# A rebuilt interference stage: operands split ahead, all matrices resident, GpSimd left out

## The chip, the cores and the metric

The kernel runs on one core of a Trainium2 chip. The time is the device time of one execution in microseconds (us). Its engines are TensorE (PE, with its weight loads PEld), VectorE (DVE), ScalarE (ACT), GpSimd (POOL) and SyncE (SP); each works through its own instructions in order and waits on semaphores for the others.

## The reference

A recommendation tower, 1024 rows, all float32. Every product of matrices is written as three products of reduced-precision parts: an operand is split into a high part (rounded to the type fp32r) and a low part (the rest), and hi x hi + hi x lo + lo x hi is added up.

```python
sr, si = enc_r(r_x), enc_i(r_x)                 # two encoders: 2048 -> 2048 -> 4 states x 512
attn_r, attn_i = attention(sr, si)              # per row, over the 4 states, then Wo_r, Wo_i
R = attn_r @ int_Wr[n].T - attn_i @ int_Wi[n].T # per state n: 512 x 512
I = attn_r @ int_Wi[n].T + attn_i @ int_Wr[n].T
f = cos(phase_i - phase_j) * strength           # for all pairs of states, per feature
sup_r, sup_i = sum_ij f * R_j, sum_ij f * I_j
sup = sup / norm(sup)                           # over 512 features, both parts
amp = sqrt((sup_r Mr - sup_i Mi)^2 + (sup_r Mi + sup_i Mr)^2)
y = mlp(concat(gelu(layernorm(amp @ post_W)), r_x))
```

The cosine is taken without angles: each (R, I) is divided by its length, and the cosine of a pair is the product of two unit vectors. Where both lengths vanish it has to be 1, which the "zero" terms add.

## The kernel before

Five stages follow each other: the encoders, the attention, the output projection, the interference, and the top. Between stages there is a barrier. This change touches the last three. Rows are worked on in `ROW_TILES` = 8 tiles of 128; a tile has `NB` = 4 x 128 columns, one 128 for each state. `DK` = 4 pieces of 128 make up the 512 features, `KH` = 2 pieces are half of them, and `EH` = 256 features are half of the results.

**Output projection** (`output_projection_phase`). For each tile and part c (real, imaginary), TensorE makes four banks of 12 matmuls each (L1024). Its operand `o` is loaded by SP (L966) and split on VectorE (L992, L994). ScalarE adds the bias (L1042) and stores the float32 result to `attn_scratch` (L1045). Meanwhile the first half of the state matrices is fetched by GpSimd's own DMAs, rounded by ScalarE and completed by GpSimd (`InterferenceWeights`, L882 to L900).

**Interference** (`interference_phase`). It runs in 16 units: all 8 tiles for the first 256 features, then all 8 again for the other 256, with the second half of the matrices loaded over the first between them. A unit of the program:

- SP loads the tile's attention in four pieces to `a_stage` (L1170), ScalarE rounds each (L1360), GpSimd subtracts to get the low part (L1241). Both passes over the tiles do this again.
- TensorE makes 96 matmuls into one of two sets of banks, real part first (L1323). The matrix is held as [-Wi, Wr, Wi] per piece, so that one 512-column product gives the real and imaginary result of 256 features.
- ScalarE copies the banks to `ri` and squares them (L1371, L1375). GpSimd adds the squares (L1247). ScalarE takes the reciprocal root and its square (L1382, L1385), VectorE and ScalarE do a Newton step on it (L1447, L1389, L1465), ScalarE makes the zero terms (L1392).
- VectorE: unit vectors (L1468), products of the pairs (L1474), their sum (L1479), plus the zero terms that GpSimd added up by pairs (L1257, L1481); the weights f (L1488, L1493); weighted sum (L1499, L1503, L1507) into `sup`, which SP stores (L1176).

In the last two units the first four tiles of `sup` are already fetched back, normalised and turned (L1425 to L1523), beside the end of VectorE's last unit, and the measurement matrices Mr, Mi are split on ScalarE and GpSimd (L1295).

**Top** (`top_phase`). The other four tiles are normalised, turned and split between the first products (L1673, L1689, L1741 to L1751, L1849, L1856), followed by the layers.

The order of the work is written out by hand: each engine's list and its semaphores are the only planner.

Of the kernel before, what the change touches and what calls it, by code (L numbers as in the profile page):

```python
# [14 lines left out]
P = 128  # L15
# [844 lines left out]
KH = DK // 2  # L860


class InterferenceWeights:


    def __init__(self, ctx, nc):

        self.parts = [ctx.enter_context(nc.sbuf_tensor(f"int_{part}", [P, N, DK, 3, EH], F32R))
                      for part in ("hi", "lo")]

        self.stage = ctx.enter_context(nc.sbuf_tensor("int_stage", [P, 2, KH, 2, EH], F32))
        self.matrix_stage = self.stage[:].rearrange("p j k m e -> p (j k m e)")
        self.rounded = ctx.enter_context(nc.semaphore("int_rounded"))

        self.loaded = [[ctx.enter_context(nc.semaphore(f"int_loaded{half}{kh}")) for kh in range(2)]
                       for half in range(2)]
        self.split = [ctx.enter_context(nc.semaphore(f"int_split{kh}")) for kh in range(2)]

    def load(self, eng, source, half, n, kh):
        if half or n:  # L880
            eng.wait_ge(self.split[kh], N * half + n)
        eng.dma_start(self.stage[:, kh, :, :, :].rearrange("p k m e -> p (k m e)"),  # L882
                      source[half, n, :, kh * KH * D:(kh + 1) * KH * D]).then_inc(self.loaded[half][kh], 16)

    def round(self, act, half, n):

        for kh in range(2):
            hi = self.parts[0][:, n, KH * kh:KH * (kh + 1), :, :]
            act.wait_ge(self.loaded[half][kh], 16 * (n + 1))
            act.activation(hi[:, :, 1:3, :], self.stage[:, kh, :, :, :], ACT.Copy)  # L890
            act.activation(hi[:, :, 0, :], self.stage[:, kh, :, 1, :], ACT.Copy, scale=-1.0) \
                .then_inc(self.rounded, 1)

    def low(self, eng, half, n, kh):

        hi, lo = (x[:, n, KH * kh:KH * (kh + 1), :, :] for x in self.parts)
        eng.wait_ge(self.rounded, 2 * (N * half + n) + kh + 1)
        eng.tensor_tensor(lo[:, :, 1:3, :], self.stage[:, kh, :, :, :], hi[:, :, 1:3, :].bitcast(F32),
                          ALU.subtract)
        eng.tensor_tensor(lo[:, :, 0, :], hi[:, :, 2, :].bitcast(F32), self.stage[:, kh, :, 1, :],  # L900
                          ALU.subtract).then_inc(self.split[kh], 1)


class MeasurementInputs:


# [6 lines left out]
    def __init__(self, ctx, nc, int_w):  # L913
        flat = [x[:].rearrange("p n k m e -> p (n k m e)") for x in int_w.parts]
        at = self.PLACES * DK * D
        self.wts = [x[:, 0:at].rearrange("p (w k e) -> p w k e", w=self.PLACES, k=DK) for x in flat]
        self.sup_t = [x[:, at:at + 2 * DK * HALF].rearrange("p (c k x) -> p c k x", c=2, k=DK)
                      for x in flat]
        self.ident = ctx.enter_context(nc.sbuf_tensor("m_ident", [P, P], F32))
        self.eps = ctx.enter_context(nc.sbuf_tensor("m_eps", [P, 1], F32))  # L920


def output_projection_phase(nc, t, scr, int_w):

    with ExitStack() as ctx:
# [9 lines left out]
        attn_sb = sb("attn_sb", [P, 2 * DK, NB])  # L938
        wo_stage = attn_sb[:].rearrange("p (c k) x -> p c k x", c=2)
# [4 lines left out]
        wo_loaded = [sem(f"wo_loaded{c}") for c in range(2)]  # L944
        wo_rounded = sem("wo_rounded")
        wo_split = sem("wo_split")
        o_loaded = [sem(f"o_loaded{c}") for c in range(2)]
# [3 lines left out]
        bank_read = sem("wo_bank_read")  # L951
        attn_stored = [sem(f"attn_stored{c}") for c in range(2)]

        block = ctx.enter_context(nc.Block())
        FILLS = 2 * DK

        @block.sync
        def _(sp):
            sp.dma_start(wo_bias[:], t["wo_bias"]).then_inc(bias_loaded, 16)

            def load(tile, c, first=False):
                if not first:
# [7 lines left out]
            for c in range(2):  # L970
                sp.dma_start(wo_stage[:, c, :, :].rearrange("p k e -> p (k e)"), t["wo"][c]) \
                    .then_inc(wo_loaded[c], 16)
                load(0, c, first=True)
            with sp.Fori(1, ROW_TILES) as tile:
                for c in range(2):
                    load(tile, c)

        @block.gpsimd
        def _(pool):
            pool.wait_ge(o_split, 1)  # L980
            for kh in range(2):
                int_w.load(pool, t["int_w"], 0, 0, kh)
            for n in range(N):
                for kh in range(2):
                    int_w.low(pool, 0, n, kh)
                    if n + 1 < N:
                        int_w.load(pool, t["int_w"], 0, n + 1, kh)

        @block.vector
        def _(dve):  # L990
            def split(stage, parts, rounded, done, count):
                dve.tensor_copy(parts[0], stage).then_inc(rounded, 1)  # L992
                dve.wait_ge(rounded, count)
                dve.tensor_tensor(parts[1], stage, parts[0].bitcast(F32), ALU.subtract).then_inc(done, 1)  # L994


            dve.sem_inc(bank_full, FILLS)
            def split_o(tile, c):
                dve.wait_ge(o_loaded[c], 32 * (tile + 1))

                dve.wait_ge(bank_full, FILLS * tile + DK * (c + 1))
                split(o_stage[:, c, :, :], [x[:, c, :, :] for x in o], o_rounded, o_split,
                      2 * tile + c + 1)

            for c in range(2):
                dve.wait_ge(wo_loaded[c], 16)
                split(wo_stage[:, c, :, :], [w[:, c, :, :] for w in wts], wo_rounded, wo_split, c + 1)
                split_o(0, c)
            with dve.Fori(1, ROW_TILES) as tile:
                for c in range(2):  # L1010
                    split_o(tile, c)

        @block.tensor
        def _(pe):
            with pe.Fori(0, ROW_TILES) as tile:
                for c in range(2):
                    pe.wait_ge(wo_split, c + 1)
                    pe.wait_ge(o_split, 2 * tile + c + 1)
                    for et in range(DK):
                        pe.wait_ge(bank_read, FILLS * tile + DK * c + et + 1)  # L1020
                        n = 0
                        for k in range(DK):
                            for wp, op in PARTS:
                                last = pe.matmul(banks[:, DK * c + et, :],  # L1024
                                                 wts[wp][:, c, k, et * P:(et + 1) * P], o[op][:, c, k, :],
                                                 start=n == 0, stop=n == 3 * DK - 1)
                                n += 1
# [3 lines left out]
        def _(act):  # L1031
            act.sem_inc(bank_read, FILLS)
            for c in range(2):
                act.sem_inc(attn_stored[c], 16)
            act.wait_ge(bias_loaded, 16)

            def project(tile, c):
                act.wait_ge(attn_stored[c], 16 * (tile + 1))
                for et in range(DK):
                    x = DK * c + et  # L1040
                    act.wait_ge(bank_full, FILLS * (tile + 1) + x + 1)
                    act.activation(attn_sb[:, x, :], banks[:, x, :], ACT.Identity,  # L1042
                                   bias=wo_bias[:, c, et:et + 1]).then_inc(bank_read, 1)
                act.wait_ge(bank_read, FILLS * (tile + 1) + DK * (c + 1))
                act.dma_start(scr["attn"][tile, c].rearrange("k p x -> p k x"),  # L1045
                              attn_sb[:, DK * c:DK * (c + 1), :]).then_inc(attn_stored[c], 16)

            for n in range(N):
                for c in range(2):
                    project(n, c)  # L1050
                int_w.round(act, 0, n)
            with act.Fori(N, ROW_TILES) as tile:
                for c in range(2):
                    project(tile, c)
            for c in range(2):
                act.wait_ge(attn_stored[c], 16 * (ROW_TILES + 1))
# [5 lines left out]
def interference_phase(nc, t, scr, strength, int_w, meas):  # L1062

    with ExitStack() as ctx:
# [3 lines left out]
        def sem(name):  # L1079
            return ctx.enter_context(nc.semaphore(name))  # L1080

        a_stage = sb("a_stage", [P, 2, KH, NB])
        a = [sb("a_hi", [P, 2, DK, NB], F32R), sb("a_lo", [P, 2, DK, NB], F32R)]
        ri = sb("ri", [P, 2, N, 2, EH])
# [5 lines left out]
        zero = newton.rearrange("p (n e) -> p n e", n=N)  # L1090
# [4 lines left out]
        zeros = sb("pair_zeros", [P, len(PAIRS), EH])  # L1095
        f = zeros[:, 0:N, :]
        sup = sb("sup", [P, 2, 2, EH])
        s_tile = sb("s_tile", [P, 2, N, N])


        EARLY = ROW_TILES // 2
        m_stage = [int_w.matrix_stage, a_stage[:].rearrange("p j k x -> p (j k x)")]
        early = [x[:, i * 2 * D:(i + 1) * 2 * D].rearrange("p (c e) -> p c e", c=2)
                 for x in (int_w.matrix_stage, ri[:, 0, :, :, :].rearrange("p n c e -> p (n c e)"))
                 for i in range(2)]
# [918 lines left out]
```

## Time and profile before

| | |
|---|---|
| Three runs | 3283.43, 3279.58, 3282.34 us (median 3282.34) |
| Profiled execution, its span | 3283.2 us |
| Mean granted clock of TensorE | 0.950 |
| Busy share of the span | PE 91%, PEld 74%, DVE 43%, ACT 29%, POOL 40% |
| Output projection (first to last matmul) | 2296.9 to 2473.6 us |
| Interference (first matmul to last `sup`) | 2486.6 to 3092.7 us |
| Top (first product to last read) | 3097.6 to 3281.5 us |

The chain that ended last holds only the top stage (5% TensorE, 1% VectorE of the span), because the trace's chain stops at the barrier; stages before it are read by themselves. Durations of TensorE matmuls overlap: what counts is the distance from start to start.

### The profile page before, as it was taken

Reading aid. Unit: us, or ns where it says so; the run is one execution under the profiler, and the core shown is the slowest. Engines: PE = TensorE matmul, PEld = TensorE weight load, DVE = VectorE, ACT = ScalarE, POOL = GpSimd, SP = SyncE. Lnnn points to the kernel's source line nnn. Section 1 sums busy time; section 2 is a strip of 40 time slices with the busy share of each in tenths; the row PEclk is TensorE's granted clock in tenths of the full one; section 3 lists DMA queues with packets and bytes.
Section 4 is the critical chain, followed back from the end, with each engine's and each line's share of the span. In section 5 each row is a group of like instructions: output and inputs, shape, how many; then the busy total and the mean of one; then the engine's idle time right before and its main releaser. Section 6 shows DMA issues by size and latency. Waiting matters only on the chain. (4 is left out here: it accounts for less than half of the span.)

```text
span 3283.2 us, 35299 instructions
## 1 busy us (share of the span) xinstructions
PE 2975.1 (91%) x13136; PEld 2439.9 (74%) x13136; DVE 1403.7 (43%) x1133; ACT 951.9 (29%) x1188; POOL 1307.9 (40%) x766
## 2 busy tenths in 40 slices
PE   8999999999999999996999999997997765777397
PEld 6888887888888888885888888886886653565275
DVE  4333365433221030002333333333333997999725
ACT  2000011101121020002555565554323333333323
POOL 5555556555445454445100000000305676776300
PEclk9999999999999999998999999998999886888698
DMA  5222235323454252224011111102863222222100
GB/s 177 74 73 73 68 121 176 115 73 126 148 173 147 74 170 74 73 73 142 21 32 51 51 51 51 51 26 74 239 173 103 70 65 94 66 80 80 64 20 32
DMA packets 157266, 299.17 MB, mean 91 GB/s; under 512 B 14369, under 2 KB 51233, under 8 KB 155810
## 3 DMA queue, kind: packets, MB, share of 16 engines
q1 hardware_dynamic: 132194, 225.07, 22.8%
q10 hardware_dynamic: 22848, 69.21, 5.4%
q0 software_dynamic: 2176, 4.26, 0.5%
q8 instruction: 28, 0.46, 0.1%
q14 instruction: 20, 0.16, 0.0%
HBM read 208.32 MB, written 90.18 MB: 91 GB/s over the span
## 5 line engine op out<-in xcount | busy, mean ns | idle before, releaser
L217 PE MATMUL ps<-mov_hi,w_hi 128*128 128x512 f32 x2176 | 674.7, 391 | 19.1 <-DVE mov_lo L351 11.9
L217 PE MATMUL ps<-mov_hi,w_lo 128*128 128x512 f32 x2176 | 672.0, 390 | 0.0
L217 PE MATMUL ps<-mov_lo,w_hi 128*128 128x512 f32 x2176 | 671.7, 390 | 0.0
L193 POOL TENSOR_TENSOR w_hi<-w_stage,zeros 128x512 fp32r<-128x512 f32 x272 | 383.2, 1409 | 665.8 <-PE ps L217 507.6
L217 PEld LDWEIGHTS ps<-mov_hi,w_hi 128*128 128x128 f32 x2176 | 409.1, 188 | 109.2 <-issue 12.3
L217 PEld LDWEIGHTS ps<-mov_hi,w_lo 128*128 128x128 f32 x2176 | 409.7, 188 | 85.3
L217 PEld LDWEIGHTS ps<-mov_lo,w_hi 128*128 128x128 f32 x2176 | 409.5, 188 | 85.3
L196 POOL TENSOR_TENSOR w_lo<-w_stage,w_hi 128x512 fp32r<-128x512 f32 x272 | 425.0, 1562 | 21.3
L267 ACT ACTIVATE out_sb<-ps,bias_cols 128x1024 f32<-128x1024 f32 x68 | 76.0, 1118 | 1088.9 <-PE ps L217 1088.9
L1323 PE MATMUL ri_banks<-int_hi,a_hi 128*128 128x512 f32 x512 | 223.3, 436 | 158.1 <-POOL a_lo L1241 124.4
L882 POOL DMA_DIRECT2D int_stage<-in_int_w x8 | 5.9, 739 | 728.0 <-DVE o_lo L994 726.2
L1323 PEld LDWEIGHTS ri_banks<-int_hi,a_hi 128*128 128x128 f32 x512 | 104.6, 204 | 200.2 <-POOL a_lo L1241 138.3
L795 DVE TENSOR_TENSOR masked<-ps_x,same_row 128x1024 f32<-128x1024 f32 x64 | 78.4, 1224 | 335.5 <-PE ps_x L635 335.5
L1323 PE MATMUL ri_banks<-int_lo,a_hi 128*128 128x512 f32 x512 | 216.0, 422 | 0.0
L1323 PE MATMUL ri_banks<-int_hi,a_lo 128*128 128x512 f32 x512 | 215.0, 420 | 0.0
L365 DVE TENSOR_TENSOR dev<-out_sb,shift 128x1024 f32<-128x1024 f32 x30 | 39.3, 1309 | 402.3 <-ACT out_sb L267 402.3
L713 ACT ACTIVATE k_both<-banks,qk_bias 64x512 f32<-64x512 f32 x256 | 174.8, 683 | 71.1 <-PE banks L608 68.4
L1241 POOL TENSOR_TENSOR a_lo<-a_stage,a_hi 128x1024 fp32r<-128x1024 f32 x64 | 190.4, 2994 | 11.1 <-ACT a_hi L1360 11.0
L1257 POOL TENSOR_TENSOR pair_zeros<-ri_squares 128x768 f32<-128x768 f32 (+2 forms) x48 | 124.5, 2619 | 148.1 <-ACT ri_squares L1392 148.1
L781 DVE CAST sr_hi<-sr_stage 128x512 fp32r<-128x512 f32 x32 | 11.6, 424 | 342.4 <-DMA sr_stage<-u_scratch 342.4
L351 DVE TENSOR_TENSOR mov_lo<-load_sb,mov_hi 128x1024 fp32r<-128x1024 f32 x48 | 76.1, 1616 | 166.7 <-ACT mov_hi L302 166.4
L608 PE MATMUL banks<-sr_hi,qkv_hi 128*128 128x512 f32 x256 | 105.3, 412 | 29.6 <-DVE qkv_lo L770 21.8
(231 smaller groups left out, 4856.6 us busy)
## 6 DMA issues: line engine op xcount, KB each, us to landing
w_stage<-in_w_enc SPq DMA_DIRECT2D x272, 256.0 KB, 2.9
u_scratch<-out_sb ACTq DMA_DIRECT2D x68, 512.0 KB, 2.6
a_stage<-attn_scratch SPq DMA_DIRECT2D x64, 512.0 KB, 3.6
load_sb<-u_scratch SPq DMA_DIRECT2D x32, 512.0 KB, 5.1
h_scratch<-load_sb ACTq DMA_DIRECT2D x32, 512.0 KB, 4.9
load_sb<-h_scratch SPq DMA_DIRECT2D x32, 512.0 KB, 4.6
o_scratch<-o_sb SPq DMA_DIRECT2D x64, 256.0 KB, 2.0
o_stage<-o_scratch SPq DMA_DIRECT2D x32, 512.0 KB, 6.5
```

The source lines that it names most:

```text
L193: pool.tensor_tensor(w[0][:, q, :], w_stage[:, q, :], zeros[:], ALU.add) \
L196: pool.tensor_tensor(w[1][:, q, :], w_stage[:, q, :], w[0][:, q, :].bitcast(F32), ALU.subtract).then_inc(w_split, 1)
L217: last = pe.matmul(ps[:, j, half * HALF:(half + 1) * HALF], w[wp][:, q, kk * P:(kk + 1) * P], mov[mp][:, k, half * HALF:(half + 1) * HALF] ...
L267: act.activation(out_sb[:, j, :], ps[:, j, :], ACT.Identity, bias=bias[:, bass.ds(tile, 1)]).then_inc(tile_out, 1)
L351: dve.tensor_tensor(mov[1][:, k, :], load_sb[:, k % PLACES, :], mov[0][:, k, :].bitcast(F32), ALU.subtract) \
L365: dve.tensor_tensor(dev[:], out_sb[:, j, :], shift[:], ALU.subtract).then_inc(centred, 1)
L608: last = pe.matmul(banks[:, x % BANKS, :], lhs, rhs, start=n == 0, stop=n == len(products) - 1)
L713: return act.activation(dst.rearrange("p g x -> p (g x)"), banks[src, (4 * et + m) % BANKS, :], ACT.Identity, scale=scale, bias=qk_bias[sr ...
L795: dve.tensor_tensor(masked[:].rearrange("p g m b -> p (g m) b"), ps_scores.rearrange("p k (x b) -> p (k x) b", b=GR), same_row[:].unsqueez ...
L1241: pool.tensor_tensor(lo, a_stage[:, kh, :, :], hi.bitcast(F32), ALU.subtract) \
L1257: last = pool.tensor_tensor(zeros[:, at:at + n, :], zero[:, i + 1:N, :], zero[:, i, :].unsqueeze(1).broadcast_to([P, n, EH]), ALU.add)
L1323: last = pe.matmul(banks[:, j, n, :, :].rearrange("p c e -> p (c e)"), a[ap][:, c, k, n * P:(n + 1) * P], int_w.parts[wp][:, n, k, cols, : ...
```

## The change

**Projection.** It now delivers the attention already split. ScalarE writes the rounded high part straight from the bank with the bias, VectorE the low part by one scalar_tensor_tensor, and both are stored in pairs of pieces (four 512 KB stores a part c in place of one of 1 MB). TensorE's banks come free by the low part. The matrices of states 0 to 2 (1 MB for half a state) go through one stage, on SP's queue behind the head loads, rounded by ScalarE after tiles 1 to 6 and completed by GpSimd. All loops are written out.

**Interference.** One pass: a tile's 192 matmuls make all 512 features, state by state, from chunks of half a state (three places). Real and imaginary results have banks of their own. The imaginary part is negated by ScalarE for each chunk, instead of a negated matrix. The matrix of the last state is loaded at the start of this stage. VectorE still works in units of 256 features, two a tile.

**GpSimd** has only constants and the last state's two subtracts. The added squares and the pair sums of the zero terms are VectorE's; the first of each weight's three terms is ScalarE's (Identity with scale and bias); the second half of Newton's step is one VectorE instruction.

**The end.** `sup` is one buffer of a whole tile. The early norms and turns of four tiles leave this stage; the top stage does all eight tiles, the first four ahead of its first product, with a second place for the turned tile in `top_banks`. Mr and Mi are completed on VectorE.

```diff
@@ output projection: SP, ScalarE, VectorE
+            for tile in range(1, ROW_TILES):
+                for c in range(2):
+                    load_o(tile, c)
+                if tile - 1 < INT_HALVES:
+                    load_int(tile - 1)      # waits for int_split of the half before
...
+            def low_attn(tile, c, et):
+                x = DK * c + et
+                dve.wait_ge(hi_out, FILLS * tile + x + 1)
+                dve.scalar_tensor_tensor(attn[1][:, et, :], banks[:, x, :], wo_bias[:, c, et:et + 1],
+                                         attn[0][:, et, :].bitcast(F32), ALU.add, ALU.subtract) \
+                    .then_inc(lo_out, 1)
...
+            for tile in range(ROW_TILES):
+                for c in range(2):
+                    for et in range(DK):
+                        low_attn(tile, c, et)
+                    if tile + 1 < ROW_TILES:
+                        split_o(tile + 1, c)
...
+                    if et % 2 == 0 and 2 * tile + c:
+                        act.wait_ge(attn_stored[et // 2], 32 * (2 * tile + c))
+                    act.wait_ge(bank_full, FILLS * tile + x + 1)
+                    act.activation(attn[0][:, et, :], banks[:, x, :], ACT.Identity,
+                                   bias=wo_bias[:, c, et:et + 1]).then_inc(hi_out, 1)
@@ interference: SP
+            for i in range(A_PLACES + 1, CHUNKS * ROW_TILES):
+                load_a(i)                   # waits for chunk_used of chunk i - 3
+                if i % CHUNKS == CHUNKS - 1 and i // CHUNKS >= 2:
+                    tile = i // CHUNKS - 2
+                    sp.wait_ge(sup_done, 2 * (tile + 1))
+                    sp.dma_start(scr["sup"][tile].rearrange("c p e -> p c e"), sup[:]).then_inc(sup_stored, 16)
@@ interference: TensorE
+            TERMS = (((REAL, 0), (NEG_IMAG, 1)), ((REAL, 1), (IMAG, 0)))
+            def products(tile, n):
+                if tile:
+                    pe.wait_ge(ri_out, 4 * (tile - 1) + 2 * (n // 2) + 2)
+                for kh in range(2):
+                    if tile == 0 and n == N - 1:
+                        pe.wait_ge(last_split, kh + 1)
+                    pe.wait_ge(a_negated, CHUNKS * tile + 2 * n + kh + 1)
...
@@ interference: ScalarE
+            for u in range(UNITS):
...
+                zero_states(u)              # waits for unit_done
+                if chunk < CHUNKS * ROW_TILES:
+                    negate(chunk)
+                    chunk += 1
+                if half == 0:
+                    squares(u + 1)
+                begin_f(u)                  # waits for first_cos; four Identity passes
...                                           # negate, reads of pair 1 and squares (half 1), negate
+                if u + 1 < UNITS:
+                    first_guess(u + 1)      # waits for mag2_done
...                                           # negate, reads of pair 0 (half 0)
@@ interference: VectorE, one unit
+                step(made)                  # unit vectors, three products of pairs
+                step(dve.tensor_tensor(cos, cos, prod[:, :, 1, :], ALU.add))
+                dve.wait_ge(zero_done, u + 1)
+                step(add_zeros(0, 0, 3))
+                dve.tensor_tensor(cos[:, 0:3, :], cos[:, 0:3, :], zeros[:, 0:3, :], ALU.add) \
+                    .then_inc(first_cos, 1)
+                add_zeros(3, 1, 2)
+                step(add_zeros(5, 2, 1))
+                step(dve.tensor_tensor(cos[:, 3:6, :], cos[:, 3:6, :], zeros[:, 3:6, :], ALU.add))
+                dve.wait_ge(f_begun, u + 1)
...                                           # eight scalar_tensor_tensors of 256
+                dve.tensor_tensor(weighted, z, by_part(f, N), ALU.mult).then_inc(ri_read, 1)
+                if u + 1 < UNITS:
+                    add_squares(u + 1)
...
+                if half == 0 and tile:
+                    dve.wait_ge(sup_stored, 16 * tile)
+                dve.tensor_tensor(sup[:, :, half * EH:(half + 1) * EH], weighted[:, 0, :, :],
+                                  weighted[:, 1, :, :], ALU.add) \
+                    .then_inc(sup_done, 1)
+                if u + 1 < UNITS:
+                    invert(u + 1)           # Newton: newton *= mag2; mag2 = (newton - 3) * root
@@ top: ScalarE (VectorE alike, with scale and low_sup)
+            norms(0)
+            for tile in range(TILES_HALF):
+                if tile + 1 < TILES_HALF:
+                    norms(tile + 1)
+                round_sup(tile)
```

## Rows read from the trace of the kernel before

**Rows 1.** Windows by stage: length, busy us (instructions) per engine, PEclk, DMA share, GB/s
```profile
2297.00:2474.00 177.00, 176.59 (x768) 145.71 (x768) 57.66 (x32) 55.60 (x80) 37.43 (x24) 0.99 0.72 198
2474.00:2487.00 13.00, 0.39 (x1) 0.40 (x2) 0.00 (x0) 2.43 (x3) 3.39 (x7) 0.58 0.45 161
2556.00:2725.00 169.00, 122.06 (x481) 94.86 (x480) 167.29 (x115) 65.12 (x69) 119.94 (x40) 0.86 0.24 76
```

**Rows 2.** By source line: ns min/median/max of one instruction, L1479 and L1488
```profile
L1479 DVE TENSOR_TENSOR prod<-prod x16: 1757/3804/3815, 2532.3 to 3080.0; 128x1536 f32<-128x1536 f32 x16
L1488 DVE TENSOR_SCALAR pair_zeros<-prod,s_tile x64: 399/822/4577, 2540.0 to 3084.5; 128x256 f32<-128x256 f32 x64
```

**Rows 3.** Timeline of GpSimd, its last work of the stage: start, us
```profile
3073.91 5.48 POOL L1295 TENSOR_TENSOR int_lo<-int_hi,a_stage 128x2048 fp32r<-128x2048 f32 x1
```

**Rows 4.** Timeline of VectorE, last unit, after GpSimd's last work: start, us
```profile
3079.98 1.76 DVE L1479 TENSOR_TENSOR prod<-prod 128x1536 f32<-128x1536 f32 x1
3084.99 1.67 DVE L1493 SCALAR_TENSOR_TENSOR pair_zeros<-prod,s_tile,pair_zeros 128x256 f32<-128x256 f32 x4
3088.46 2.29 DVE L1499 TENSOR_TENSOR unit<-ri,pair_zeros 128x2048 f32<-128x2048 f32 x1
3090.79 1.22 DVE L1503 TENSOR_TENSOR unit<-unit 128x1024 f32<-128x1024 f32 x1
```

**Rows 5.** Timeline of VectorE, stores of `sup` of units 0, 1 and 15
```profile
2555.62 0.69 DVE L1507 TENSOR_TENSOR sup<-unit 128x512 f32<-128x512 f32 x1
2589.69 0.69 DVE L1507 TENSOR_TENSOR sup<-unit 128x512 f32<-128x512 f32 x1
3092.05 0.69 DVE L1507 TENSOR_TENSOR sup<-unit 128x512 f32<-128x512 f32 x1
```

**Rows 6.** Waits, 2510 to 3060: total us, times, longest us
```profile
PE ri_banks L1323 <- POOL a_lo L1241: 111.4, 16, 10.0
```

**Rows 7.** Windows after a pause, with two pauses, and in full flow
```profile
2602.00:2605.50 3.50, 3.50 (x8) 2.45 (x9) 3.47 (x2) 0.00 (x0) 3.50 (x2) 0.50 0.44 150
2532.00:2543.00 11.00, 7.33 (x31) 5.33 (x30) 10.89 (x5) 4.78 (x5) 11.00 (x4) 1.00 0.26 95
3016.10:3032.20 16.10, 16.10 (x70) 12.97 (x70) 15.93 (x18) 5.48 (x7) 6.04 (x2) 1.00 0.34 132
```

**Rows 8.** Timeline of ScalarE and chain of waits, top stage
```profile
3102.20 1.06 ACT L1741 ACTIVATE unread<-top_sup 128x1024 f32<-128x1024 f32 x1 [6.54 <-DMA top_sup<-sup_scratch]
3245.89 2.94 ACT y L1807 x4
```

**Rows 9.** By tile: ns min/median/max, ScalarE on 512 and GpSimd on 2048 elements
```profile
L891 ACT ACTIVATE int_hi<-int_stage x16: 612/614/617, 2323.4 to 2779.1; 128x512 fp32r<-128x512 f32 x16
L1295 POOL TENSOR_TENSOR int_lo<-a_stage,int_hi x1: 4544/4544/4544, 3051.6 to 3051.6; 128x2048 fp32r<-128x2048 f32 x1
```

**Rows 10.** DMA issues: count, KB each, median us to landing
```profile
a_stage<-attn_scratch SPq DMA_DIRECT2D x64, 512.0 KB, 3.6
o_stage<-o_scratch SPq DMA_DIRECT2D x32, 512.0 KB, 6.5
u_scratch<-out_sb ACTq DMA_DIRECT2D x68, 512.0 KB, 2.6
```

**Rows 11.** Chain of waits and VectorE's timeline, top stage, tiles 4 and 5
```profile
3097.57 12.59 PE top_banks L1689 x48
3103.91 0.75 DVE L1849 TENSOR_SCALAR top_sup<-top_sup,norm 128x1024 f32<-128x1024 f32 x1
3110.16 0.87 PE ps_turn L1673 x8
3111.07 1.03 ACT L1751 ACTIVATE sup_t_hi<-ps_turn 128x1024 fp32r<-128x1024 f32 x1 [0.28 <-PE ps_turn L1673]
3112.13 1.23 DVE L1856 TENSOR_TENSOR sup_t_lo<-ps_turn,sup_t_hi 128x1024 fp32r<-128x1024 f32 x1 [0.61 <-ACT sup_t_hi L1751]
```

**Rows 12.** Groups of ScalarE by line: count, busy us, mean ns
```profile
L1382 ACT ACT_TABLE_LOAD x3 | 3.8, 1283 | 0.1
```

More of the change, by code:

```diff
@@ L860, with add_last, half @@
 KH = DK // 2
+UNITS = 2 * ROW_TILES
+MATRIX = DK * D
 class InterferenceWeights:
     def __init__(self, ctx, nc):
[L868 to L901, printed above, removed]
+        self.state = [ctx.enter_context(nc.sbuf_tensor(f"int_{n}", [P, 2, DK, 2, D], F32R)) for n in range(N - 1)]
+    def add_last(self, ctx, nc):
+        self.state.append(ctx.enter_context(nc.sbuf_tensor(f"int_{N - 1}", [P, 2, DK, 2, D], F32R)))
+    def half(self, part, n, kh):
+        return self.state[n][:, part, KH * kh:KH * (kh + 1), :, :].rearrange("p k m e -> p (k m e)")
 class MeasurementInputs:
@@ L959, in _, with load_o @@
             sp.dma_start(wo_bias[:], t["wo_bias"]).then_inc(bias_loaded, 16)
-            def load(tile, c, first=False):
-                if not first:
+            def load_o(tile, c):
+                if tile:
                     sp.wait_ge(o_split, 2 * (tile - 1) + c + 1)
@@ L968, in load, with load_int @@
                         .then_inc(o_loaded[c], 16)
[L970 to L974, printed above, removed]
+            def load_int(j):
+                if j == 0:
+                    sp.wait_ge(wo_split, 2)
+                else:
+                    sp.wait_ge(int_split, j)
+                sp.dma_start(stage[:], t["int_w"][j // 2, :, j % 2 * MATRIX:(j % 2 + 1) * MATRIX]) \
+                    .then_inc(stage_loaded, 16)
@@ L981, in _ @@
[L981 to L987, printed above, removed]
+            for j in range(INT_HALVES):
+                pool.wait_ge(int_rounded, j + 1)
+                pool.tensor_tensor(int_w.half(1, j // 2, j % 2), stage[:],
+                                   int_w.half(0, j // 2, j % 2).bitcast(F32), ALU.subtract) \
+                    .then_inc(int_split, 1)
@@ L989, in _, with split_wo @@
         @block.vector
         def _(dve):
[L991 to L997, printed above, removed]
+            def split_wo(c):
+                hi, lo = (w[:, c, :, :].rearrange("p k e -> p (k e)") for w in wts)
+                dve.wait_ge(stage_loaded, 16 * (c + 1))
+                dve.tensor_copy(hi, stage[:]).then_inc(wo_rounded, 1)
+                dve.wait_ge(wo_rounded, c + 1)
+                dve.tensor_tensor(lo, stage[:], hi.bitcast(F32), ALU.subtract).then_inc(wo_split, 1)
@@ L1053, in _ @@
+                    if et == 2:
+                        store(tile, c, 0)
+                store(tile, c, 1)
+            for tile in range(ROW_TILES):
                 for c in range(2):
                     project(tile, c)
-            for c in range(2):
-                act.wait_ge(attn_stored[c], 16 * (ROW_TILES + 1))
+                if 1 <= tile <= INT_HALVES:
+                    j = tile - 1
+                    act.wait_ge(stage_loaded, 16 * (2 + j + 1))
+                    act.activation(int_w.half(0, j // 2, j % 2), stage[:], ACT.Copy).then_inc(int_rounded, 1)
@@ L1094, in interference_phase @@
         cos = prod[:, :, 0, :]
[L1095 to L1105, printed above, removed]
@@ L1869, in split_amp @@
                     .then_inc(amp_split, 1)
+            scale(0)
+            for tile in range(TILES_HALF):
+                if tile + 1 < TILES_HALF:
+                    scale(tile + 1)
+                low_sup(tile)
             for n in range(2 * DK):
```

710 lines of the change are left out of this document (305 added, 405 removed).

## Prediction

> **What bounds the kernel now.** I read four views in turn. First the table by stage [rows 1]: in the output projection TensorE is busy 176.59 of 177 us, so TensorE is the limit there. In the steady part of the interference stage (169 us) VectorE is busy 167.29 us, TensorE only 122.06 us, GpSimd 119.94 us. A busy VectorE need not be a working one, so next I looked at how long equal work takes. A 1536-element sum lasts 3.80 us in the median but 1.76 us at best, and a 256-element tensor_scalar spreads from 0.40 to 4.58 us [rows 2]. The last unit says why: the last GpSimd subtract ends at 3073.91 + 5.48 = 3079.39 [rows 3], and from 3079.98 the same VectorE lines take 1.76 us and finish the unit in 12.8 us [rows 4]. So VectorE's 98% is partly waiting, inside its instructions, for GpSimd. The stores of `sup` give the period: 2589.69 - 2555.62 = 34.07 us a unit [rows 5]. Last, the waits [rows 6]: TensorE stands up to 10 us a time behind GpSimd's low half of the attention operand, and restarts at clock 0.50 (1.2 of 2.4 GHz), 8 matmuls in 3.5 us, against 70 (the first already running, so 69 steps of 0.233 us) in 16.1 us at 1.00 [rows 7]. In short: 16 units at VectorE's pace, stretched by GpSimd, then a tail and a top stage in which TensorE is the path.
>
> **The new unit on VectorE.** Durations are those without GpSimd: 2048 elements 2.29, 1536 1.76, 1024 1.22, 512 0.69, 256 0.42 (1.67 / 4) [rows 4, 5]; 768 lies between 0.69 and 1.22, I take 0.95. Unit vectors 2.29. Three products (1536, 1024, 512) 3.67. Sum of the two parts 1.76. Zero terms and their sums, now here: three of 768, one of 512, one of 256, 3.96. Eight scalar_tensor_tensors 3.34. Weighting 2.29. Adding the squares, moved from GpSimd, 1.22. The two closing sums 1.22 + 0.69. The two Newton steps 2 x 1.22 (no row has the second's form at 1024; 1.22 is the nearest by size; ends 0.75 and 1.7). Sum 22.9. Some 12 dependent steps cost about 0.04 each in the gaps of [rows 4], and overlaps of independent ones give about as much back. What is late next:
> - Newton's first step waits for two ScalarE passes over 1024 (about 1.06 each [rows 8]) behind the added squares, while VectorE has only the closing sums (1.91): about 0.4 stays open.
> - ScalarE begins the weights with four 256-element passes: four of 512 with two pointer operands take 2.94 [rows 8], less half of their streaming (4 x 0.22 = 0.88, from 1.06 for 1024 against 0.61 for 512 [rows 8, 9]) is 2.06. VectorE has 2.06 of other work after the first three cosines (0.69 + 0.42 + 0.95): hidden, just.
> - `sup` is now one buffer. Its store of tile t is queued on SP behind chunk load 8t+23, which waits for TensorE's chunk 8t+20. That chunk starts after ScalarE has begun the weights in unit 2t+2 (12.4 us into it), ends 5.6 later, and the store then needs some 0.8 to issue and about 2.6 to land (512 KB from SBUF [rows 10]): 21.5, where VectorE wants the buffer at about 20.3. About 1.2 us a tile, 0.6 a unit.
> Together 22.9 + 0.4 + 0.6 = 24.0 us a unit. Ends: 23.0 (no stalls) and 27.1 (first rival).
>
> **TensorE beside it.** Still 96 matmuls a unit: 96 x 0.233 = 22.4 us, so it idles 1.6 us a unit, at the point where ScalarE negates the next chunk only after beginning the weights. Two pauses in one 11 us stretch (3.67 us idle in all) left the clock at 1.00 [rows 7]; I count nothing. A chunk load is 512 KB like a load of `a_stage`, 3.6 us [rows 10], in 512-byte rows instead of 2 KB; it has 11 us (two chunks) before TensorE needs it, less the wait for ScalarE's turn. Four negations of 512 elements cost ScalarE 4 x 0.61 [rows 9]; its sum of some 12 us a unit leaves it half idle.
>
> **The interference stage in sum.** From the first to the last `sup`: 3092.74 - 2556.31 = 536.4 us before [rows 5]. That includes the change of halves, which goes, since all matrices are resident. After: 15 x 24.0 = 360: -176. The head grows: before, 2556.3 - 2486.6 = 69.7 from TensorE's start (13.0 us of idle after 2474 [rows 1]). After, a whole tile has to be multiplied: 192 x 0.233 = 44.8 and 1.5 for a slow start, then reads, squares, inverse 10.1, then 20.9 of unit 0: 77.3, +7.6. The last state's matrix is loaded and split in this head: two loads, two ScalarE passes, two GpSimd subtracts of about 4.5 [rows 9], needed 33 us in; I cost it at nothing, and if it were late the head would grow by its lateness, 10 us at the outside.
>
> **The output projection.** TensorE's 768 matmuls stay. Per tile it now stores both parts, 4 MB instead of 2, loads 2 MB of heads and, in six tiles, 1 MB of matrices: 7.34e6 bytes in 177 / 8 = 22.1 us, 332 GB/s. The stretch before moved 198 GB/s at a DMA share of 0.72 [rows 1], which by proportion caps at 275 and would make such a tile 26.7 us. Per tile it is also a loop, by waits: SP issues matrix half j, behind it the heads of tile j+2 (6.5 alone [rows 10], about 9 behind 1 MB), VectorE splits them (a cast and a subtract of 2048, 1.2 to 2.29 and 2.29) and makes the four low parts that were queued behind (2.8), ScalarE stores and rounds (some 3.6, of which 1.9 the round of 2048), GpSimd subtracts (4.5 to 5.5 [rows 3, 9]) and frees the stage: 24 to 25, against 22.1 at TensorE's pace. Five turns of it cost 5 x 2.3 = 11 us. Ends: 0 (hidden) and 6 x (26.7 - 22.1) = 28, with each wait added 38.
> The Trainium skill (DMA: Bandwidth & Descriptors, Specifications) puts the limit of one core's HBM traffic at about 358 GB/s. By it a tile's 7.34 MB need an estimated 20.5 us, the projection keeps TensorE's pace and the term is 0, where the share in the row says 28; the trace does not show the limit itself.
>
> **The top stage.** The first four tiles of `sup` are no longer normalised and turned in the tail. Before, the first top matmul starts 3097.57 - 3092.74 = 4.8 us after the last `sup` [rows 5, 11]. After: three low parts of 2048 on VectorE 6.9, then the stage begins. Load 4.7 (3102.20 - 3097.5 [rows 8, 11]), norm 1.06 + 0.5 and a table load 1.28 [rows 12], scaling 1.0, turning 0.87 at full clock (1.7 at half), rounding 1.03, low part 1.23 [rows 11]: 11 to 12 for tile 0. Tile 1 goes beside it, but tile 2's load waits until tile 0 is turned (at 10), and ScalarE rounds tile 1 only after tile 2's norm (15.6): tiles 2 and 3 end at 20.4 and 22.3. So 6.9 + 0.3 + 22.3 = 29.5, +25. Ends 18 and 32. Half a stretch more at the slow clock, +1.
> At the seam from the projection the round and the GpSimd subtract become one 0.61 negation, while the last low part and its store come later: 0, between -3 and +2.
>
> **Sum.** -176 + 8 + 11 + 25 + 1 = -131: 3283.2 - 131 = 3152 of the profiled execution. The page gives that execution only its span; the median of the runs lies 0.9 below, so 3151.
>
> **Rivals.**
> A. The pauses do drop the clock, unit after unit. For: a 10 us pause brought 0.50 [rows 6, 7], and a negation waits in ScalarE's order behind VectorE. Against: the 11 us stretch at 1.00, and a TensorE that falls behind has no pause. Price: about 10 us at half clock per unit lose 24 x (0.437 - 0.233) = 4.9: 22.4 + 4.9 = 27.3 less what the pause absorbs, 27.1; 15 x 3.1 = 46: 3197.
> B. The projection becomes a transfer stage: 28 to 38 instead of 11. For: 0.72 of share already. Against: 275 is a cap only if shares add up. 3168 to 3178.
> C. The other side. What stretches VectorE is not GpSimd, but ScalarE or the transfers, which stay. Then the unit keeps its 34.07, gains the squares (1.22) and the zero sums (3.8 [rows 2]) and loses the four tensor_scalars (4 x 0.82): 35.8, and 15 x 35.8 = 537 saves nothing, and the other terms (8 + 11 + 25 + 1 = 45) stand alone: 3328. It decides from 32.8 us a unit on, (536.4 - 45) / 15. Against: with GpSimd done, the same lines ran at 1.76 [rows 3, 4].
> D. Identity and the reciprocal root need different ScalarE tables, so each unit loads two, 2 x 1.28 [rows 12]. For: no row has both in one stretch. Price: nearly all of it on the path through the weights and through Newton: 15 x 2.4 = 36: 3187.
> The Trainium skill (ScalarE: Activation LUTs, Table sets) says that identity, copy and relu are in every set, by which D costs nothing and needs no sentence in the sum; the trace shows none of it for Identity.
> That it does not do what it says (one pass, GpSimd idle) is excluded by the code as far as I can read it.
>
> **How the numbers follow.** Forecast 0.70 (3120 to 3180: unit 23.0 to 25, projection 0 to 28, top 18 to 32). A 0.11, B 0.11, C 0.04, D 0.04. Less than 0.2% (6.6 us) cannot be told from no change here. Only C ends above 3283, and a mixture near zero gets 0.01: faster 0.95, same 0.01, slower 0.04. The range takes the forecast's low end with a little for terms that all fall well, and reaches over B, D and A: 3110 to 3215.
>
> **What would show it.** Right: VectorE's 1536-element sums at 1.76, a `sup` store every 48 us, TensorE at over 85% and clock 0.95 or more in the stage, GpSimd without work there after the head. Projection: gaps of 2 to 3 us before the first matmul of tiles 3 to 7, if my loop is right. Top: first product about 29 us after the last `sup`. Wrong: 1536 sums near 3.8 (C); table loads in each unit (D); half-clock stretches in each unit (A); a unit that waits on ScalarE's negations for a chunk that has not landed, which would put all 15 units off together.

## The result, and the profile after

The changed kernel takes 3184.97 us (median of 4 runs, 3182.65 to 3187.7), beside 3282.89 of the kernel before in the same comparison: a ratio of 0.9704 [0.9691, 0.9717]. It is faster by 98 us where 131 were forecast; the time lies inside the range (3110 to 3215), 34 us above the forecast and 5 us above the band of 3120 to 3180 that the forecast's own terms allowed. The profiled execution has a span of 3180.9 us, 102.3 less than before.

The same stages as in [rows 1], now of the kernel after: output projection, seam, and 169 us of the steady interference stage. Columns: length, busy us (instructions) of each engine, granted clock, DMA share, GB/s.
```profile
2297.50:2506.30 208.80, 186.92 (x768) 151.58 (x768) 100.48 (x95) 53.55 (x69) 29.65 (x6) 0.93 0.78 259
2506.30:2517.20 10.90, 0.04 (x2) 0.04 (x1) 0.75 (x1) 1.32 (x2) 0.60 (x5) 0.72 0.69 227
2594.00:2763.00 169.00, 153.62 (x643) 122.13 (x642) 149.87 (x161) 75.41 (x97) 0.00 (x0) 0.98 0.32 96
```
The projection has become 32 us longer: TensorE does the same 768 matmuls, but is no longer busy all the time. In the interference stage TensorE does 643 matmuls where it did 481, GpSimd does nothing, and VectorE is busy 149.87 us, less than before, although it has taken over work.

What VectorE's instructions take, by source line (ns minimum/median/maximum of one), and VectorE's first and last `sup` of the stage (start, us):
```profile
L1359 DVE TENSOR_TENSOR prod<-prod x16: 1757/1757/1760, 2580.1 to 2955.3; 128x1536 f32<-128x1536 f32 x16
L1385 DVE TENSOR_TENSOR sup<-prod x16: 691/692/694, 2594.4 to 2968.3; 128x512 f32<-128x512 f32 x16
2594.40 0.69 DVE L1385 TENSOR_TENSOR sup<-prod 128x512 f32<-128x512 f32 x1
2968.30 0.69 DVE L1385 TENSOR_TENSOR sup<-prod 128x512 f32<-128x512 f32 x1
```
The 1536-element sum that spread from 1757 to 3815 ns [rows 2] now takes 1757 to 1760 sixteen times out of sixteen. First to last `sup` (ends): 2968.99 - 2595.09 = 373.9 us, against 536.4 before, and 360 in the forecast.

The waits of the interference stage that bear on this, then those of the projection (engine, line, what it waited for: us in total, times, longest):
```profile
PE ri_banks L1197 <- ACT a L1211: 26.6, 14, 2.6
DVE sup L1385 <- DMA sup_scratch<-sup: 26.0, 6, 4.6
DVE unit L1373 <- ACT unit L1252: 4.3, 15, 0.3
DVE ri_squares L1337 <- ACT ri_squares L1240: 4.0, 9, 0.5
```
```profile
ACT attn_hi L1040 <- DMA attn_scratch<-attn_lo: 69.5, 14, 10.7
DVE o_hi L984 <- DMA o_stage<-o_scratch: 41.2, 4, 11.3
PE wo_banks L1017 <- DVE o_lo L986: 21.8, 5, 5.6
SPq L948 <- POOL int L966: 116.5, 5, 23.8
```
VectorE waits 26.0 us for the one `sup` buffer, 4.4 us in each of six tiles, where 1.2 was forecast. In the projection TensorE stops before five tiles for 3.9 to 5.9 us, for VectorE's split of heads, which waits for the loads of heads, which stand on SyncE behind the load of a matrix, which waits for GpSimd. One turn of this loop (start, us): a matrix load is issued, then four loads of heads; VectorE's first split, ScalarE's round, GpSimd's subtract; the next matrix load.
```profile
2410.61 0.33 SPq L948 DMA_DIRECT2D wo_stage<-in_int_w  x1
2410.98 4.50 SPq L939 DMA_DIRECT2D o_stage<-o_scratch  x4
2423.82 1.23 DVE L984 CAST o_hi<-o_stage 128x2048 fp32r<-128x2048 f32 x1 [10.86 <-DMA o_stage<-o_scratch]
2432.13 1.92 ACT L1052 ACTIVATE int<-wo_stage 128x2048 fp32r<-128x2048 f32 x1 [1.78 <-DVE attn_lo L991]
2434.13 4.93 POOL L966 TENSOR_TENSOR int<-wo_stage,int 128x2048 fp32r<-128x2048 f32 x1 [23.55 <-ACT int L1052]
2439.09 0.33 SPq L948 DMA_DIRECT2D wo_stage<-in_int_w  x1
```

| Step of the sum | Forecast | Measured |
|---|---|---|
| First to last `sup` | -176 | -162.5 |
| TensorE's start to the first `sup` (77.9 against 69.7) | +8 | +8.2 |
| Projection (last matmul ends at 2506.2, not 2473.6; first starts 0.7 later) | +11 | +31.9 |
| Seam (11.0 against 13.0 us) | 0 | -2.1 |
| Last `sup` to the first top product (30.7 against 4.8) | +25 | +25.9 |
| Rest of the top stage (181.3 against 185.6) | +1 | -4.3 |

With the 0.7 us by which the projection starts later, the measured steps add up to -102.2.

### The profile page after: what moved, and what is told of

It reads as the page before. It is cut to its first block and busy times, and to the rows that moved or that the text cites. A ratio compares the mean times of both kernels' runs of the same rounds, so it can differ in the third digit from the quotient of the medians.

```text
span 3180.9 us, 34455 instructions
## 1 busy us (share of the span) xinstructions
PE 2949.1 (93%) x13136; PEld 2426.6 (76%) x13136; DVE 1269.1 (40%) x1217; ACT 915.1 (29%) x1175; POOL 896.9 (28%) x609
## 3 DMA queue, kind: packets, MB, share of 16 engines
q0 software_dynamic: 1024, 0.07, 0.0%
## 5 line engine op out<-in xcount | busy, mean ns | idle before, releaser
L1197 PE MATMUL ri_banks<-int,a 128*128 128x512 f32 x1536 | 369.8, 403 | 37.8 <-ACT a L1211 37.8
L1197 PEld LDWEIGHTS ri_banks<-int,a 128*128 128x128 f32 x1536 | 294.4, 193 | 113.2 <-ACT a L1211 24.2
L966 POOL TENSOR_TENSOR int<-wo_stage,int 128x2048 fp32r<-128x2048 f32 x6 | 29.6, 4941 | 894.3 <-ACT int L1052 894.3
L1017 PE MATMUL wo_banks<-o_hi,wo_hi 128*128 128x512 f32 x256 | 105.0, 410 | 39.8 <-DVE o_lo L986 39.8
L635 PE MATMUL ps_x<-k_both,q_cat 128*128 128x256 f32 x512 | 120.8, 378 | 0.0
L635 PEld LDWEIGHTS ps_x<-k_both,q_cat 128*128 128x128 f32 x512 | 96.8, 189 | 15.1
## 6 DMA issues: line engine op xcount, KB each, us to landing
o_stage<-o_scratch SPq DMA_DIRECT2D x32, 512.0 KB, 10.3
```

What stands on the lines that cost most here:

```text
L635: last = pe.matmul(ps_scores[:, g // 2, (g % 2) * 2 * P:(g % 2 + 1) * 2 * P], q_cat[:, et % 2, a, g, :], k_both[:, et % 2, a, :, g, :], st ...
L1017: last = pe.matmul(banks[:, DK * c + et, :], wts[wp][:, c, k, et * P:(et + 1) * P], o[op][:, c, k, :], start=k == 0 and (wp, op) == PARTS[ ...
L1197: last = pe.matmul(banks[:, n, c, :], a[:, place, v, ap, k, :], int_w.state[n][:, wp, KH * kh + k, m, :], start=at_first, stop=at_last)
```

## Experiments

**Where the store of `sup` stands.** One character changes:
```
-                if i % CHUNKS == CHUNKS - 1 and i // CHUNKS >= 2:
+                if i % CHUNKS == CHUNKS - 4 and i // CHUNKS >= 2:
```


> The store of each finished tile of sup is queued on SyncE behind the load of chunk 4 of the tile that TensorE is working on, instead of behind chunk 7; nothing else changes. Theory W (the wait for the one sup buffer, 26.0 us over 6 tiles, is there only because the store stands behind a chunk load that itself waits for TensorE): the wait goes to nothing, two units take 2 x 23.5 = 47 instead of 50.8 us, and 6 tiles give back 23 to 26: 3159 to 3162 us. Rival T (TensorE, with its pauses for negated chunks, is as late as VectorE): VectorE then waits for its operands instead, less than 10 us come back, 3175 or more, and the wait shows at the squares of the next tile.

Measured: 3162.07 us (3161.51 to 3164.97), ratio 0.9631 [0.9615, 0.9647]: 22.9 us less than the changed kernel. The first fence below has, from the changed kernel, VectorE's last work before the wait, SyncE's store, and VectorE's `sup` behind it; the second fence has the line of `sup` and the whole list of VectorE's waits from 2600 to 2950 in the experiment, and its steady stretch.
```profile
2792.44 1.22 DVE L1381 TENSOR_TENSOR prod<-prod 128x1024 f32<-128x1024 f32 x1
2792.95 0.58 SPq L1153 DMA_DIRECT2D sup_scratch<-sup  x1
2798.06 0.69 DVE L1385 TENSOR_TENSOR sup<-prod 128x512 f32<-128x512 f32 x1 [4.41 <-DMA sup_scratch<-sup]
```
```profile
L1385 DVE TENSOR_TENSOR sup<-prod x16: 691/692/693, 2593.8 to 2945.1; 128x512 f32<-128x512 f32 x16
DVE ri_squares L1337 <- ACT ri_squares L1240: 6.3, 14, 0.5
DVE unit L1373 <- ACT unit L1252: 4.3, 15, 0.3
2594.00:2763.00 169.00, 161.37 (x692) 129.08 (x691) 160.89 (x172) 81.30 (x102) 0.00 (x0) 1.00 0.33 99
```
The wait is gone and nothing takes its place: each tile is 47.0 us, 23.49 a unit, and TensorE does 692 matmuls in the 169 us. Theory W holds, T doesn't. The pause that the wait caused in TensorE is gone as well, and with it the half-clock stretches (0.98 became 1.00).

**Who issues the matrix loads of the projection.**
```
 @block.sync:   for c in range(2): load_o(tile, c)
-                if tile - 1 < INT_HALVES: load_int(tile - 1)
 @block.gpsimd: for j in range(INT_HALVES):
+                   pool.wait_ge(wo_split, 2) if j == 0 else pool.wait_ge(int_split, j)
+                   pool.dma_start(stage[:], t["int_w"][j // 2, :, ...]).then_inc(int_loaded, 16)
                    pool.wait_ge(int_rounded, j + 1)
```


> In the output projection GpSimd issues the six loads of the interference matrices, with the waits that stood before them on SyncE; the loads of heads no longer stand behind those waits. Theory L (a loop by waits: matrix load, heads behind it, split, round, GpSimd's subtract, next matrix load, 27.3 to 28.5 us a tile): the loop falls apart, tiles come down to 22.1 to 24.5 us, TensorE's pauses before the tiles 3 to 7 go, 20 to 28 us less: 3157 to 3165. Rival X (transfers: 7.34 MB a tile at 259 GB/s and a share of 0.78): the same bytes still have to move, tiles stay at 26.7 or more, 3178 to 3187. Rival S (ScalarE waits up to 10.7 us for the stores out of the only attention buffer): stays at 3178 to 3187 too, with these waits no shorter.

Measured: 3155.66 us (3154.51 to 3160.55), ratio 0.9613 [0.9597, 0.9629]: 29.3 less than the changed kernel. The same 111 us of the projection, of the changed kernel and of this one (columns as above):
```profile
2325.00:2436.00 111.00, 96.29 (x399) 78.13 (x398) 56.11 (x53) 31.30 (x40) 16.70 (x4) 0.92 0.80 266
```
```profile
2325.00:2436.00 111.00, 111.00 (x491) 91.93 (x491) 62.96 (x59) 32.79 (x43) 21.97 (x8) 1.00 0.98 320
```
TensorE has no pause left (111.00 of 111), the last matmul ends at 2474.67, 1.1 us later than in the kernel before. X falls: the bytes moved at 320 GB/s once nobody held them back, beyond the 275 that the share had been taken to allow. S falls too: ScalarE still waits for its stores (87.2 us in 24 waits from 2300 to 2490), and nobody is late for it. Two things went at once here: the wait in front of the heads, and the matrix ahead of them in their queue. The loads of heads now land after 7.1 us in the median (2350 to 2440), where the changed kernel took 11.7 (2350 to 2475); which of the two is worth how much of the 29.3 us, no run shows.

**Half the stores.**
```
-                for part in range(2):
+                for part in range(1 if tile else 2):
                     act.dma_start(scr["attn"][tile, pair, c, part]...
```


> Leaves part of the computation out: the low part of the projected attention is stored for the first tile alone, and the interference stage reads the first tile's chunks each time (as many bytes as before). The projection stores 2 MB a tile instead of 4, 5.2 MB in all instead of 7.3, and ScalarE issues half of the stores. Rival X (transfers): at 275 GB/s a tile needs 19 us, tiles come down to TensorE's 22.1 to 23, 25 to 30 us less: 3155 to 3160. Theory L (loop by waits): the order of issue is the same, only the landing of the heads (13 us after the matrix load's issue) comes nearer to 9: tiles of 24 to 26, 8 to 20 us less: 3165 to 3177. Rival S (waits for the stores from one buffer): those waits get shorter by half, 15 or more less.

Measured: 3176.0 us (3174.09 to 3178.87), ratio 0.9671 [0.9654, 0.9687]: 9 less than the changed kernel, inside L, far from X. The matrix loads now follow each other every 25.0 to 27.0 us, against 26.6 to 28.5; the first split of heads starts 10.3 to 12.3 us after the issue, against 11.3 to 13.2. So fewer bytes shorten one part of the loop; the loop stays. S is out: ScalarE's waits for its stores fall from 69.5 to 45.2 us (2300 to 2490), but the time by less than its 15.

**GpSimd at work again at the end.** After TensorE's last product, on a matrix that is dead by then:
```
+            for i in range(10):
+                if i == 6: pool.wait_ge(sup_done, UNITS - 1)
+                made = pool.memset(int_w.half(1, N - 1, 0)...) if i < 6 else \
+                       pool.tensor_tensor(int_w.half(1, N - 1, 0), int_w.half(0, N - 1, 0)..., 
+                                          int_w.half(0, N - 1, 1)..., ALU.subtract)
```


> GpSimd gets work again at the end of the interference stage, on a matrix that nothing needs any more (the last state's, after TensorE's last product): six writes of a constant to 2048 elements during the second last unit, then, from the end of that unit, four subtracts of 2048 elements with both operands in SBUF. Theory G (GpSimd's reads from SBUF stretch VectorE's two-operand instructions): beside the writes VectorE's sum of 1536 stays at 1.76 and the sum of 2048 at 2.29 us; beside the subtracts they take about 3.8 and 4.5, and the last unit grows from 23.5 to 30 to 34: 3191 to 3196 us. Rival C (ScalarE or the transfers stretched them): no change in either unit, 3185. Rival B (any access of GpSimd does): both units grow, 3195 to 3205.

Measured: 3198.61 us in the one run. Timeline (start, us): GpSimd's six writes beside the end of unit 13, then its subtracts beside unit 15.
```profile
2908.80 11.12 POOL L1184 MEMSET int<- 128x2048 f32 x6 [371.59 <-PE ri_banks L1209]
2914.14 2.29 DVE L1389 TENSOR_TENSOR prod<-ri,unit 128x2048 f32<-128x2048 f32 x1
2916.35 1.22 DVE L1345 TENSOR_TENSOR mag<-ri_squares 128x1024 f32<-128x1024 f32 x1
2943.05 4.51 POOL L1186 TENSOR_TENSOR int<-int 128x2048 fp32r<-128x2048 f32 x1 [23.14 <-DVE sup L1397]
2943.35 5.29 DVE L1349 TENSOR_TENSOR ri_squares<-ri_squares,mag 128x1024 f32<-128x1024 f32 x1 [0.44 <-ACT ri_squares L1252]
2947.64 5.36 POOL L1186 TENSOR_TENSOR int<-int 128x2048 fp32r<-128x2048 f32 x1
2948.68 5.40 DVE L1351 SCALAR_TENSOR_TENSOR mag<-ri_squares 128x1024 f32<-128x1024 f32 x1
2953.07 11.86 POOL L1186 TENSOR_TENSOR int<-int 128x2048 fp32r<-128x2048 f32 x2
2954.11 6.47 DVE L1362 TENSOR_TENSOR unit<-ri,mag 128x2048 f32<-128x2048 f32 x1
2960.61 5.94 DVE L1367 TENSOR_TENSOR prod<-unit 128x1536 f32<-128x1536 f32 x1
2968.32 1.76 DVE L1371 TENSOR_TENSOR prod<-prod 128x1536 f32<-128x1536 f32 x1
```
Beside the writes VectorE is undisturbed (2.29 and 1.22, as alone). Beside the four subtracts exactly four VectorE instructions are stretched, each by 4.1 to 4.2 us (1.22 to 5.29, 2.29 to 6.47), and the last unit takes 39.1 us instead of 22.5. The rows show the two taking turns: the first subtract, alone at its start, takes 4.51 and ends at 2947.56; VectorE's instruction of 1.23, begun at 2943.35, ends 1.08 behind that, at 2948.64; the second subtract, begun at 2947.64, has to let it pass and takes 5.36. C and B fall. G is right in kind, but I had taken the price too low, from the 3.80 of [rows 2], where GpSimd's instructions beside these sums were of 1024 elements: a VectorE instruction pays for what is left of GpSimd's.
The Trainium skill (SBUF — State Buffer, Who interferes with whom) says that VectorE and GpSimd share one pair of ports under an exclusive lock; the rows agree for the subtracts.

**Both edits together.** No new diff.


> Both edits of the first two experiments: the store of sup behind chunk 4's load, and GpSimd issues the matrix loads of the projection. They are in different stages. Theory (two independent waits, each on the path): the gains add, 22.9 and 29.3 off 3185: 3133 us, 3129 to 3137; every unit 23.5 us, the projection at TensorE's pace. Rival (they share something: the clock, a faster arrival that finds TensorE slower, the head waiting for the last state's matrix): less than the sum, 3139 or more.

Measured: 3132.86 us (3129.36 to 3134.1), ratio 0.9542 [0.9529, 0.9555]. The sum of the two gains gives 3132.8: independent, as expected. Its projection and 169 steady us:
```profile
2295.00:2472.00 177.00, 176.94 (x768) 145.98 (x768) 101.11 (x95) 53.16 (x69) 34.41 (x12) 0.98 0.95 306
2572.00:2741.00 169.00, 160.84 (x687) 128.10 (x685) 161.02 (x175) 82.33 (x104) 0.00 (x0) 1.00 0.34 102
```

**One part undone: GpSimd adds the squares again.**
```
 @block.gpsimd:
+            for u in range(UNITS):
+                pool.wait_ge(squares_done, u + 1)
+                if u: pool.wait_ge(step_done, 8 * (u - 1) + 4)
+                pool.tensor_tensor(mag2[:], sq[:, :, 0, :], sq[:, :, 1, :], ALU.add).then_inc(mag2_done, 1)
 @block.vector:
-                if u + 1 < UNITS: add_squares(u + 1)
```


> On the kernel with both edits: one part of the change is undone, GpSimd adds the squares of the next unit again (1024 elements, both operands in SBUF, about 2.5 us when alone), once VectorE is done with the magnitudes of this one. VectorE loses 1.22 us of work a unit, and its 0.45 us wait in front of Newton's first step goes too. Theory G (the two engines exclude each other): VectorE's next two-operand instruction stands behind GpSimd's for about 2.3 us, the unit goes from 23.5 to 24.0 to 24.8 us, 8 to 20 us more than that kernel: 3141 to 3153. Rival P (GpSimd works beside it for nothing): the unit falls to what TensorE takes, 22.4 plus its pauses, 10 to 16 us less: 3117 to 3123.

Measured: 3143.12 us (3139.78 to 3144.64), ratio 0.9572 [0.9558, 0.9587]: 10.3 more than the kernel with both edits, units of 24.0 and 24.3 us. Theory G. Two neighbouring units, GpSimd and the VectorE instructions that meet it:
```profile
2730.51 2.29 DVE L1375 TENSOR_TENSOR prod<-ri,unit 128x2048 f32<-128x2048 f32 x1
2731.21 3.85 POOL L1179 TENSOR_TENSOR mag<-ri_squares 128x1024 f32<-128x1024 f32 x1 [25.85 <-ACT ri_squares L1235]
2732.84 3.31 DVE L1377 TENSOR_TENSOR prod<-prod 128x1024 f32<-128x1024 f32 x1
2750.58 3.08 POOL L1179 TENSOR_TENSOR mag<-ri_squares 128x1024 f32<-128x1024 f32 x1 [15.52 <-DVE prod L1341]
2751.72 5.13 DVE L1371 SCALAR_TENSOR_TENSOR unit<-prod,s_scaled,unit 128x256 f32<-128x256 f32 x8 [0.29 <-ACT unit L1254]
```
In the first, VectorE came first: GpSimd's sum takes 3.85, and VectorE's next instruction 3.31 instead of 1.22. In the second the eight short ones take 5.13 instead of 3.38. In a tile, VectorE saves 2 x 1.22 of work and one wait of 0.45 and stands 2.09 + 1.75 longer: a loss of 0.95 of the 1.3 us by which the tile grew.

**Four buffers at the start of the top stage.**
```
+        def sup_at(tile):
+            if tile in (2, 3): return y[:, 2 * (tile - 2):2 * (tile - 1), 0:D]
+            return sup[:, tile % 2, :, :]
-                if tile >= 2: sp.wait_ge(turned, tile - 1)
+                if tile >= 4: sp.wait_ge(turned, tile - 3 if tile < 6 else tile - 1)
```


> On the kernel with both edits: the top stage loads the first four tiles of sup into four buffers at once (tiles 2 and 3 into memory that the stage uses later), instead of tiles 2 and 3 behind the turning of tiles 0 and 1. Theory Q (ScalarE's and VectorE's queues set the 24 us before the first product, the loads only their beginning): four norms, rounds and one table load are 11.7 us of ScalarE, behind a first landing at 4.7 and before the last low part, with turnings between: first product 2 to 5 us earlier, 3128 to 3131 where that kernel takes 3133. Rival R (the wait for a buffer sets it): 6 to 9 us earlier, 3124 to 3127. Rival N (four loads at once land later for tile 0): no gain or a loss, 3132 to 3136.

Measured: 3130.21 us (3129.18 to 3130.45), ratio 0.9534 [0.9519, 0.9548], the lowest time here. By the times alone it can't be told from the kernel with both edits; the trace can. Start of the stage's loads and first product, of that kernel and of this one:
```profile
2920.56 0.94 SPq L1513 DMA_DIRECT2D top_sup<-sup_scratch  x2
2930.32 11.08 SPq L1513 DMA_DIRECT2D top_sup<-sup_scratch  x4
2933.88 1.06 ACT L1628 ACTIVATE unread<-top_sup 128x1024 f32<-128x1024 f32 x1 [2.53 <-DMA top_sup<-sup_scratch]
2943.38 8.91 PE L1576 MATMUL top_banks<-int 128*128 128x512 f32 x26 [2.37 <-DVE int L1748]
```
```profile
2923.42 0.94 SPq L1518 DMA_DIRECT2D top_sup<-sup_scratch  x2
2924.40 0.98 SPq L1518 DMA_DIRECT2D y<-sup_scratch  x2
2934.47 1.05 ACT L1635 ACTIVATE unread<-y 128x1024 f32<-128x1024 f32 x1
2943.59 8.76 PE L1583 MATMUL top_banks<-int 128*128 128x512 f32 x27 [2.37 <-DVE int L1754]
```
From the first load to the first product 22.82 became 20.17: 2.65 us, theory Q. ScalarE's wait of 2.53 for tile 2 is gone. That what is left is its own queue and its waits for the turnings fits, but was not tried further.

## Why the prediction was right, and where it was off

**What was right, and what was luck.** The direction and the largest term follow from the mechanism. That the time lies in the range is in part luck: two waits were mis-sized, both too low, and together they carry it out of the forecast's own band. The range reaches there only because it was drawn over rivals A, B and D, and B and D did not happen.

**The mechanism was right.** GpSimd stretched VectorE. The 1536-element sums at 1.76 say so, and two experiments show it from the other side: put GpSimd's reads back and VectorE's instructions stretch at once. Rival C is dead. (By [rows 1] VectorE was busy for 99% of its 169 us, not 98%.)

**The unit.** Without the wait for `sup` the forecast was 23.4 us; it is 23.49. (The terms written down, 22.9 + 0.4 + 0.6, add up to 23.9 and not to 24.0, which is 1.5 us over 15 units.) The terms that no row had shown came out so: 768 elements 0.96 (taken 0.95), Newton's second form 1.23 (taken 1.22), the wait before Newton 0.45 (0.4), the wait for ScalarE's start of the weights 0.29 (costed as just hidden).

**The wait for `sup` was mis-sized**: "some 0.8 to issue and about 2.6 to land (512 KB from SBUF [rows 10])". The store began 19.1 us into the unit, not 18.1, and landed 5.1 later, not 3.4, and VectorE wanted the buffer at 19.8, not 20.3: 4.4 instead of 1.2. The 2.6 was that of another store, one from ScalarE's queue in another stage; the store of `sup` itself, then of 256 KB, had 4.3 in the median in the kernel before, a row that I passed over. In the changed kernel the six stores that are waited for stand right behind a chunk load on the same queue, and land after 5.1 in the median, in the experiment too. The last two of the stage have no load in front of them and land after 3.3 and 2.8: the price held for a store alone. The mechanism, place and order were right; the edit of one character shows that the place of the store made the whole wait. Of the 26.0 us of waits 22.9 were time: a unit with the wait hides Newton's behind it, and the next comes 22.95 behind it instead of 23.49, so 26.0 - 6 x 0.54 = 22.8.

**The projection failed in one term**: "behind it the heads of tile j+2 (6.5 alone [rows 10], about 9 behind 1 MB)". From the issue of the matrix to the first split they took 11.3 to 13.2 us, 12.3 in the mean. The rest of the loop was as forecast (8.3 to ScalarE's round, 6.95 from there to GpSimd's end, against 8.0 and 6.9), so the turn is 27.7 us instead of 24.4, 5.6 above TensorE's 22.1. Five times 5.6 is 28 of the 31.9 us. Behind each of the five pauses TensorE's granted clock is 0.50 at first. The changed kernel stores twice the bytes beside these loads; with half of the stores the turn falls by 2.0, 1.2 of it before the first split, so the stores are a part of it but not all. Rival B had the price right (28 to 38) with the wrong mechanism: it was called a transfer stage, and with 320 GB/s in the same 111 us it was not. The estimate from the Trainium skill (DMA: Bandwidth & Descriptors, Specifications), that 7.34 MB need about 20.5 us and hide, holds in that experiment only, where TensorE keeps its 22.1, and the limit behind it no run shows; in the changed kernel the matrix loads in the heads' queue, with their waits, decided.

**Rival A happened only in small.** It had about 10 us at half clock in every unit. In the changed kernel the clock drops at most once a tile. A pause and the stretch behind it:
```profile
2657.90:2660.90 3.00, 0.41 (x3) 0.06 (x1) 2.68 (x6) 2.77 (x6) 0.00 (x0) 1.00 0.38 112
2661.30:2664.60 3.30, 3.30 (x10) 2.53 (x9) 3.23 (x7) 3.30 (x4) 0.00 (x0) 0.50 0.07 21
```
Eight matmuls start in these 3.3 us (the row counts the ones under way too), where at 1.00 it is 14. From 2650 to 2870 there are five such pauses of 3.0 us. Behind four the clock is 0.50 for 3.4 us, behind the fifth it stays at 1.00. The pause itself came from the wait for `sup`: without that wait TensorE's pauses are 1.3 to 1.9 us and the clock stays at 1.00 there. A cost of these stretches does not show: what came back with them is no more than VectorE's wait.

**Head and top stage** came out within 1 us of the forecast; the first product follows 30.7 us after the last `sup` instead of 4.8. The rest of the top stage was forecast at +1 and is -4.3: TensorE spends 20 us of it at half clock, where it was 31 in the kernel before, which would explain a difference of this size; why there is less of it was not tried.

**Rival D** is out: from 2500 to 2970 ScalarE loads a table once. The Trainium skill (ScalarE: Activation LUTs, Table sets) had said that identity, copy and relu are in every set; the trace agrees.

## What to carry to other kernels

An engine at 99% may be standing inside its instructions: compare the fastest and the median of equal instructions before moving work to a second engine, because a small sum on GpSimd cost VectorE more than doing it. Price a store or a load by the row of the same transfer in the same queue, with what stands in front of it; both misses here (2.6 for 5.1, 9 for 12.3) took a transfer for alone that wasn't. And where an engine issues transfers in order, a wait in front of one is a wait for all behind it: two such places, each cured by moving where a transfer is issued, were worth 52 us of 3185.

## What the hardware showed that I had not expected

Four subtracts of GpSimd's stretched four VectorE instructions by 4.1 to 4.2 us each, whatever their size (1024, 1536 or 2048 elements), while six writes of 1.85 us stretched none. The DMA share is not a gauge of how much more can be moved: the projection before moved 198 GB/s at 0.72, which by proportion ends at 275, and the one of the second experiment moved 320 at 0.98, with TensorE still the limit.
